# One pass for the first layer norm, and another TensorE order in two attentions

## What was changed

All 16 tiles are normalised in one pass: x is loaded in two halves, VectorE makes all statistics, GpSimd one root of 16 columns, and VectorE writes all 16 tiles to a buffer of their own (in the space of oT), with a semaphore step after each second tile. In L0a and L2x TensorE's order changes: the turn of the second head comes first; in an even half the product with V and the scores follow, then the turn of the first head and the fills; in an odd half the turn back of the output, the turn of the first head, the fills, and then the scores. The lists of ScalarE, VectorE and GpSimd in the attentions stay as they are, and so does L2a.

```diff
         ve = sb("ve", [P, T])
         rstd = sb("rstd", [P, T])
         xn = sb("xn", [P, T, D])
+        first_stats = sb("first_stats", [P, NT, 6])
+        first_mv = sb("first_mv", [P, NT, 2])
+        first_ve = sb("first_ve", [P, NT])
+        first_rstd = sb("first_rstd", [P, NT])
         lg = sb("lg", [P, NT, 16])
         wexp = sb("wexp", [P, NT, 16])
         nanf = sb("nanf", [P, 8])
 
+        first_xn = oT[:, :].rearrange("p (n d) -> p n d", d=D)
         rel_rows = hT[:, 0, :, :]
         v_all = hT[:, :, :, :].rearrange("p a c n -> p (a c n)").rearrange("p (b k n) -> p b k n", b=B, k=2)
         rel_out = oT[:, :].rearrange("p (t h b d) -> p t h b d", t=T, h=16, b=B)
...
         @block.sync
         def _(sp):
             x_view = d["x"].rearrange("(n p) d -> p n d", p=P)
-            sp.dma_start(x[:, :, :], x_view).then_inc(s_load["x"], 16)
+            for i, half in enumerate(("x", "x2")):
+                sp.dma_start(x[:, 8 * i:8 * i + 8, :], x_view[:, 8 * i:8 * i + 8, :]).then_inc(s_load[half], 16)
             if "L0a" in LAYERS:
 
                 sp.dma_start(d["rel_ext"][0:REL_ROWS, :], d["rel"]).then_inc(s_rel_ext, 16)
...
                     if z + ROOM < SLOTS:
                         fetch(z + ROOM)
 
-            for b in range(B):
-                inverse_root()
+            pool.wait_ge(s_var, 1)
+            g.tensor_tensor(first_rstd[:, :], first_ve[:, :], mhalf[:, 0:1].broadcast_to([P, NT]), ALU.pow).then_inc(s_rstd, 1)
+            powers[0] = 1
             for layer in LAYERS:
                 if layer in ATT:
                     a = ATT[layer]
...
                     tails[0] += 1
                     pe.wait_ge(s_xn, n + 1)
                     for t in range(T):
-                        ins = across(m[:, P * t:P * t + P], xn[:, t, :])
+                        rows = first_xn[:, T * b + t, :] if layer == "init" else xn[:, t, :]
+                        ins = across(m[:, P * t:P * t + P], rows)
                 elif kind == "qk":
                     dh64 = ATT[layer]["dh"] == 64
                     at = 128 * item[2] if dh64 else 0
...
                             ins = across(psT[m % 2][:, 256 * i + P * t:256 * i + P * t + P], block_prob(m, i)[:, P * t:P * t + P])
                         ins.then_inc((s_half_tr0, s_half_tr1)[i], 1)
 
-                def turn(m):
+                def turn(m, heads):
                     n, H = m // 2, 2 * q0 + m
-                    for i in range(2):
+                    for i in heads:
                         if layer == "L2x":
                             pe.wait_ge(s_half_clip, 2 * m + i + 1)
                         else:
...
 
                 for m in range(-5, NH + 12):
                     z = m - LAG
-                    if z % 2 == 0 and 0 <= z // 2 - 1 < NH // 2:
-                        weigh(z // 2 - 1)
+                    if layer == "L2a":
+                        if z % 2 == 0 and 0 <= z // 2 - 1 < NH // 2:
+                            weigh(z // 2 - 1)
+                        if 0 <= z < NH:
+                            turn_blocks(z)
+                        if z % 2 and 0 <= (z - 3) // 2 < NH // 2:
+                            back((z - 3) // 2)
+                        if 0 <= m + 2 < NH:
+                            scores(m + 2)
+                        fills(layer, m)
+                        continue
                     if 0 <= z < NH:
-                        (turn_blocks if layer == "L2a" else turn)(z)
-                    if z % 2 and 0 <= (z - 3) // 2 < NH // 2:
-                        back((z - 3) // 2)
-                    if 0 <= m + 2 < NH:
-                        scores(m + 2)
-                    fills(layer, m)
+                        turn(z, (1,))
+                    if z % 2:
+                        if 0 <= (z - 3) // 2 < NH // 2:
+                            back((z - 3) // 2)
+                        if 0 <= z < NH:
+                            turn(z, (0,))
+                        fills(layer, m)
+                        if 0 <= m + 2 < NH:
+                            scores(m + 2)
+                    else:
+                        if 0 <= z // 2 - 1 < NH // 2:
+                            weigh(z // 2 - 1)
+                        if 0 <= m + 2 < NH:
+                            scores(m + 2)
+                        if 0 <= z < NH:
+                            turn(z, (0,))
+                        fills(layer, m)
 
             def experts(layer):
                 f = FFN[layer]
...
                     if 0 <= m < NE and m % E == E - 1 and layer != last_block:
                         tail_center(layer, m // E)
 
-            dve.wait_ge(s_load["x"], 16)
-            for b in range(B):
-                tail_moments("init", b)
-                tail_center("init", b)
+            for n in range(NT):
+                if n % 8 == 0:
+                    dve.wait_ge(s_load["x2" if n else "x"], 16)
+                ins = v.bn_stats(first_stats[:, n, :], x[:, n, :])
+            link(ins)
+            for n in range(NT):
+                ins = v.bn_aggr(first_mv[:, n, :], first_stats[:, n, :])
+            link(ins)
+            ts(first_ve[:, :], first_mv[:, :, 1], LN_EPS, None, ALU.add).then_inc(s_var, 1)
+            powers[0] = 1
+            dve.wait_ge(s_rstd, 1)
+            for n in range(NT):
+                ins = ts(first_xn[:, n, :], x[:, n, :], first_mv[:, n, 0:1], first_rstd[:, n:n + 1], ALU.subtract, ALU.mult)
+                if n % T:
+                    ins.then_inc(s_xn, 1)
+            normed[0] = B
 
             dve.wait_ge(s_const, 15)
             for layer in LAYERS:
```

More of the change, by code:

```diff
@@ L449, in h_state @@
             return qz[:, 1536 + 256 * (b % 2):1792 + 256 * (b % 2)]
-        s_load = {n: sem(f"s_load_{n}") for n in ["x", "ctx", "vec", "b1", "bias", "rel", "gw"] + LAYERS}
+        s_load = {n: sem(f"s_load_{n}") for n in ["x", "x2", "ctx", "vec", "b1", "bias", "rel", "gw"] + LAYERS}
         s_relbias = sem("s_relbias")
```

## The program it belongs to

```python
def _layernorm(x, axis=-1, eps=1e-05):
    m = jnp.mean(x, axis=axis, keepdims=True)
    v = jnp.var(x, axis=axis, keepdims=True)
    return (x - m) / jnp.sqrt(v + eps)
...
# L0a
attn = jnp.einsum('bhqd,bhkd->bhqk', q, k) * scale
attn = jax.nn.softmax(attn, axis=-1)
...
attn = attn + bias[None]
out = jnp.einsum('bhqk,bhkd->bhqd', attn, v)
...
# L2x
attn = jnp.einsum('bhqd,bhkd->bhqk', q, k) * scale
attn = jnp.clip(attn, -CLAMP, CLAMP)
attn = jax.nn.softmax(attn, axis=-1)
attn = jnp.where(jnp.any(jnp.isnan(attn)), jnp.asarray(1.0 / Nkv, attn.dtype), attn)
x = jnp.einsum('bhqk,bhkd->bqhd', attn, v).reshape(B, Nq, Cq)
return x @ Wo + bo
```

## Where the time went without the edit

| | |
|---|---|
| median of 3 runs | 2515.43 us |
| lowest and highest | 2508.33 and 2516.5 us |
| profiled execution, time | 2515.02 us |
| profiled execution, span | 2513.1 us |
| TensorE busy (page, part 1) | 2152.1 us, 86% |
| VectorE busy | 1499.8 us, 60% |
| ScalarE busy | 1193.3 us, 47% |
| GpSimd busy | 839.9 us, 33% |
| TensorE busy from 100 to 240 us (in L0a) | 132.93 of 140 us |
| TensorE busy from 1440 to 1460 us (in L2x) | 19.09 of 20 us |

### One profiled run, no edit

How to read it: one execution, slowest core, us unless ns; L and a number is a source line. 1 busy time by engine, 2 the same in 40 slices (tenths; PEclk the granted TensorE clock), 3 DMA queues, 4 the chain that set the end, 5 groups by cost and what they waited for, 6 DMA issues and landing times. The chain is left out here.

```text
span 2513.1 us, 49175 instructions
## 1 busy us (share of the span) xinstructions
PE 2152.1 (86%) x16557; PEld 1628.5 (65%) x16557; DVE 1499.8 (60%) x4113; ACT 1193.3 (47%) x3534; POOL 839.9 (33%) x1531
## 2 busy tenths in 40 slices
PE   5999799996897797998997999799966999992597
PEld 4666577774676575887775666588844677762364
DVE  3777456565436565675565777588855566555423
ACT  2777456562234563222675788322222666550132
POOL 2334555332661342233111666100000443330254
PEclk9999899998899898998897999799977999995698
DMA  5000000001120001001000000000000020000012
GB/s 185 2 1 2 1 3 5 4 5 70 42 63 15 1 1 57 1 1 31 2 3 2 2 2 1 1 1 1 1 1 1 1 95 17 3 5 2 16 40 79
DMA packets 28310, 48.25 MB, mean 19 GB/s; under 512 B 4785, under 2 KB 21633, under 8 KB 26817
## 3 DMA queue, kind: packets, MB, share of 16 engines
q1 hardware_dynamic: 22948, 34.63, 4.1%
q0 software_dynamic: 5120, 10.50, 1.4%
HBM read 36.72 MB, written 8.42 MB: 18 GB/s over the span
## 5 line engine op out<-in xcount | busy, mean ns | idle before, releaser
L800 POOL TENSOR_SCALAR prob<-prob,share 128x256 f32<-128x256 f32 x640 | 294.2, 478 | 442.9 <-DVE share L2322 442.9
L1032 ACT ACTIVATE prob<-psS,peak 128x256 f32<-128x256 f32 x640 | 294.2, 472 | 226.6 <-DVE peak L2303 226.6
L2303 DVE TENSOR_REDUCE peak<-psS 128x2 f32<-128x512 f32 x320 | 206.2, 686 | 183.7 <-PE psS L1442 183.5
L1285 PE MATMUL psT<-ident,prob 128*128 128x128 f32 x2048 | 292.6, 285 | 0.3 <-ACT probT L929 0.3
L1285 PEld LDWEIGHTS psT<-ident,prob 128*128 128x128 f32 x2048 | 227.9, 144 | 90.9 <-issue 79.5
L694 POOL TENSOR_TENSOR rstd<-ve,mhalf 128x2 f32<-128x2 f32 x104 | 72.9, 701 | 600.6 <-DVE ve L1929 600.5
L929 ACT ACTIVATE probT<-psT 128x512 f32<-128x512 f32 x240 | 145.2, 605 | 10.3 <-PE psT L1285 7.7
L1442 PE MATMUL psS<-qz 64*128 64x256 f32 x896 | 127.0, 402 | 5.8 <-ACT prob L1032 5.8
L1032 ACT ACTIVATION_READ_ACCUMULATOR prob<-psS,peak 128x1 f32 x640 | 129.7, 203 | 0.0
L2322 DVE RECIPROCAL share<-total 128x2 f32<-128x2 f32 x320 | 52.2, 163 | 116.8 <-ACT prob L1032 116.7
L2329 DVE COPY probT<-psT 128x512 f32<-128x512 f32 x160 | 110.0, 688 | 2.0 <-PE psT L1285 1.7
(11 more groups left out here) (564 smaller groups left out, 5477.4 us busy)
## 6 DMA issues: line engine op xcount, KB each, us to landing
wA<-in_L0f_up SPq DMA_DIRECT2D x1, 2048.0 KB, 16.5
wA<-in_L0f_down SPq DMA_DIRECT2D x1, 2048.0 KB, 21.0
wA<-in_L0f_b SPq DMA_DIRECT2D x1, 2048.0 KB, 7.5
wA<-in_L3f_gate SPq DMA_DIRECT2D x1, 2048.0 KB, 9.1
wA<-in_L3f_up SPq DMA_DIRECT2D x1, 2048.0 KB, 13.6
wA<-in_L3f_down SPq DMA_DIRECT2D x1, 2048.0 KB, 18.1
wB<-in_L1f_w SPq DMA_DIRECT2D x3, 512.0 KB, 8.9
wA<-in_L2f_gate SPq DMA_DIRECT2D x1, 1152.0 KB, 5.5
```

What stands on the lines that cost most here:

```text
L800: ins = g_.tensor_scalar(z, z, share[:, 2 * (g % 2) + i, t:t + 1], 1.0, ALU.mult, ALU.mult)
L1032: ins = a_.activation(prob[:, 2 * (g % 2) + i, 256 * t:256 * t + 256], psS[i][:, 256 * t:256 * t + 256], ACT.Exp, bias=peak[:, i, t:t + 1] ...
L1285: return nc.tensor.transpose(out_, in_, ident[:, :])
L2303: v.tensor_reduce(peak[:, i, :], psS[i][:, :].rearrange("p (t k) -> p t k", t=T), AX.X, ALU.max, negate=True).then_inc(s_pair_max, 1)
```

## Expected

With TensorE busy 94% of the time in the first and clipped attention, only its idle time could be won there. Gains of 9.5 (start) + 4 + 2 (attentions), about 15 us, gave 2501 us, range 2490 to 2511 us.

## On the chip

Faster: a run takes 0.86% less time than it did.

The changed kernel took 2492.69 us, the median of 4 runs (2488.31 to 2498.27), against 2514.57 us before; the ratio is 0.9914, interval 0.9896 to 0.9932, so 17 to 26 us less. In a second set of 6 runs it took 2494.52 us against 2510.54 us, ratio 0.9923 (0.9902 to 0.9944).

What follows compares the result with a forecast made beforehand.

Steps and rivals of the forecast that it cites:

- The start: 9 to 10 us predicted: First layer norm: one pass replaces eight rounds of 21.6 us; 9 to 10 us counted as gained.
- 12.7 us: First layer norm in one pass: VectorE's runs 10.7 us, GpSimd's root 0.9 us, last turn and copy 1.1 us.
- The first attention: 4 us predicted: First attention: product's waits for VectorE's division, 6.6 us, mostly go and side work fills part of a stall; 4 us gained.
- the forecast of 5.7 us: Attention quads without side work: held at about 5.7 us by the second head's exponentials, where they were 5.6 to 6.5 us.
- the one hold: ScalarE copies the first head's turn before the second head's exponentials, 0.86 us; the next scores of that bank wait for them.
- The clipped attention: 2 us predicted: Clipped attention: product's waits for VectorE's division, 8.8 us, mostly go; 2 us gained.
- GpSimd's clipping: Clipped attention: GpSimd's clipping is also needed sooner, named beside the gain of only 2 us.
- The opposite outcome: Both attentions: exponential chain binds every quad, 0.4 us in 64 quads, gives back 25 us: 2531 us; slower 0.05.

Runs made afterwards that it cites:

- The three parts alone: Kernel before with only the start, only the first attention's order, or only the clipped attention's order changed: 2510.63, 2506.43 and 2509.10 us against 2514.36 us.

## Afterwards

### Why the prediction was right, and where its terms were off

A quad is four heads of one batch of 256 rows; each of the two attentions has 32 of them, four to a batch. A fill is side work put between: projections, output products, and turned rows of the next layer. Where times are compared "at equal clock", the time at half of TensorE's clock is taken out, at 0.32 us of span for each microsecond, from a straight line over 36 runs of the kernel before.

**The outcome.** The forecast was 2501 us with a range of 2490 to 2511 us; the kernel took 2492.69 us, and 2494.52 us in more runs. The main cause is the start: the layer norm in one pass, with x in two loads, brings the first scores of the first attention from 55.4 us to 44.3 us, 11.1 us. The first attention gives 5.2 us more, the clipped one 0.4 us. That is 16.7 us, and the span fell by 16.6 us between the two profiled runs, both at a mean granted clock of 0.923. The agreement is partly luck: the lead was 16.3 us at the end of the first attention, only 12.9 us at the first scores of the second block's cross attention (819.9 against 832.8 us), and it grew again later, in stretches that the change doesn't touch. The remaining microseconds of the medians go with TensorE's granted clock. The 11.1 us are shown at their stage, by two further kernels as well (10.7 us with the start changed alone, 8.7 us with x in one load), and not by the whole time: with the start changed alone the kernel took 2510.63 us against 2514.36 us, which is within the noise, and 7.8 us less at equal clock.

**The start: 9 to 10 us predicted, 11.1 us measured.** The mechanism was right: eight rounds through four engines became one. The terms were off. The prediction priced the pass at 12.7 us where the eight rounds took 21.6 us. That gives 8.9 us, which I rounded up to 9 to 10 us with no row behind it. The pass took 13.7 us, so it gained only 7.9 us. I took VectorE's 16-fold runs at the price of its pairs, 10.7 us; in one run they took 3.31 + 1.17 + 4.27 = 8.75 us. I took the root of 16 columns as 0.9 us from 0.72 us for 2 columns; it took 2.94 us. The last turn and copy took 1.6 us instead of 1.1 us, and 0.4 us went between the steps. What made up for it was not in the sum: x in two loads, about 2.3 us (with one load the first scores stood at 46.7 us), and 0.9 us less between the last copy and the first scores, whose cause was not looked for. The Trainium skill, Perfetto Trace Analysis, section DMA Optimizations, says that smaller DMAs may let some start sooner; the trace agrees, as the statistics started at 4.93 us with two loads and at 7.42 us with one.

**The first attention: 4 us predicted, 4.7 us measured** from the first to the last copy of a product with V (185.08 to 180.37 us), and 0.5 us from the first scores to the first such copy. The prediction had TensorE's product wait for VectorE's division of the quad before, and the new order free it. These waits, 8.9 us in 11 places up to 250 us, are gone. They were worst where the next layer's statistics pushed VectorE's copy back: such a quad took 6.49 us and takes 5.78 us. Quads without side work got slower, from 5.61 us to 5.78 us, as the forecast of 5.7 us had it, and the timeline puts that down to ScalarE's order. I named the second head's exponentials as the one hold; with them moved ahead of the first head's copy the quad took 5.82 us, and now TensorE's next turn waits 0.23 us for that late copy. So the hold is ScalarE's list as a whole behind the later turn, not that one operation. This is read from two timelines; no run made these quads faster.

**The clipped attention: 2 us predicted, 0.4 us measured.** This term failed, and for a reason that I had not looked at. I priced the new order of the turns and not the other half of the edit, that after every second half the fills now stand ahead of the scores. There the turn of the output waits for VectorE's last division of the batch, 9.6 us in 8 places where it was 5.2 us, and now it holds the scores as well, and with them VectorE and ScalarE. GpSimd's clipping, which I had named as a reason to expect less here, is not what took the gain: with only these fills put behind the scores again, and the clipping as it was, the attention took 193.0 us instead of 204.8 us, and a full batch 25.3 us instead of 26.6 us (26.8 us before the change). So the new order of the turns with the fills behind the scores is 12 us faster in this attention than the old order, and the place of the fills takes nearly all of it. By estimate 3 us of that loss are a fall of TensorE's granted clock in the last batch (0.81, 0.50 and 0.84 in three stretches of 4 us, behind a wait of 1.65 us), which does not occur with the fills behind the scores.

**The opposite outcome.** I feared that the exponentials would bind all 64 quads by 0.4 us. My own 5.7 us against 5.6 us for a quad without side work gave 0.1 us, and it did lose 0.17 us. But quads in which VectorE had held the product gained 0.7 us, and those with projections 0.08 us, so that a batch in the first attention went from 24.1 us to 23.6 us.

**The clock.** The prediction had no term for it. The start alone gained only 3 us by its ratio (0.9988), though its first scores came 10.7 us earlier: it spent 401.7 us at half clock, 14.6 us more than the kernel before. From its first scores to the copy of its first product the granted clock was 0.50, and the same instructions took 18.1 us where they had taken 16.1 us at 0.58. The order in the first attention alone had 13.6 us less at half clock than before, and gained 8 us by the medians, of which the stage shows 4.7 us. The whole change has 12.9 us less, worth 4.1 us by the fit. In the changed kernel the first attention begins at half clock (0.50, 1.2 GHz, from 44.3 us on), after TensorE has waited 3.2 us for its first masked queries. So far this agrees with the Trainium skill, TensorE: Matmul & The Clock Gate, Part 1, which says that "the default state is throttled, and activity releases the throttle". But no run here shows why the lengths of the later stretches differ from kernel to kernel. That stays open. The three parts alone add to 11.8 us at equal clock where the whole has 15.1 us; the difference is hardly above the scatter of the runs, about 2.8 us for such a sum, so whether the parts help each other is open too.

### What to carry to other kernels

Where an edit moves two kinds of work in one in-order list, price each move alone: here a new turn order with the side work left behind the scores was 12 us faster in one attention, and with the side work ahead of the scores 0.4 us. Side work that waits for another engine belongs behind the work that feeds the engines, unless the slack in front of it has been measured. A long run of short operations is priced from such a run, or from how the time grows with the count, and not from a pair. And before a small gain is put down to an edit, compare the time at half clock over many runs: two parts of this change differed by 28 us in it, which is worth 9 us by the fit, more than either of them gains at equal clock.

### What the runs showed of the hardware that I had not expected

- GpSimd's power to -1/2 took 0.70 us (the median) for 128x2 elements and 2.94 us for 128x16: 14 columns more cost 2.24 us, 0.16 us each.
- VectorE's short operations cost less each in a long run than in a pair: statistics 0.21 us in a run of 16 against 0.245 us, aggregations 0.073 us against 0.125 us, subtractions 0.27 us against 0.30 us. One of the statistics alone lasts 0.28 us and two take 0.49 us, so neighbours overlap, and 16 take 3.31 us: 0.28 us and 15 steps of 0.20 us.
- A wait of TensorE of 1.5 to 1.65 us in the last batch of the clipped attention was followed by about 7 us at half clock, in three traces of kernels with the changed order there. With waits of 1.3 us and of 0.5 us at that place, in one run each, the clock stayed at 1.00. What decides it was not found.
- The mean granted clock of the kernel before varied between 0.918 and 0.928 over its runs, and its span by 16 us with it. Kernels that differ by no more than an order of work have different means over ten runs: 401.7 us at half clock with the start changed alone, 373.5 us with the order in the first attention alone.
